# The projection's weight in one tensor with the transposed input, the input's halves in another order, and later turns in the fifth product

## What was changed

The weight and the transposed input lie side by side in one DRAM tensor and in one SBUF tensor of 128 x (128 + 4096); the first of the three loads brings the weight and chunks 0 and 1 together (4608 bytes per partition, before 512 and 4096 bytes in two loads). Four loads become three, and one semaphore goes. The residual is written over the same columns as before. Chunks 3 to 7 of the input are halved ahead of tiles 1, 2, 3, 4 and 6 (before: 0, 0, 0, 2 and 4). `NORM_TURN` goes from 5 to 6. The 512-byte pad moves, so the tensors between it and the weight's old place lie 1024 bytes per partition lower.

```diff
-X_SPLIT = [0, 0, 0, 0, 0, 0, 2, 4]
+X_SPLIT = [0, 0, 0, 1, 2, 3, 4, 6]
...
-TURN, NORM_TURN = 8, 5
+TURN, NORM_TURN = 8, 6
...
-        w_first = sbuf("w_first", [D, D])
-
-        sbuf("pad", [D, D])
...
-        w[FIRST] = w_first[:]
...
-        resid = sbuf("resid", [D, N])
+        sbuf("pad", [D, D])
+
+
+        input_and_weight = sbuf("input", [D, D + N])
+        w[FIRST] = input_and_weight[:, 0:D]
+        resid = input_and_weight[:, D:D + N]
...
             def load_x(piece):
-                of_piece = bass.ds(sum(X_PIECES[:piece]) * CHUNK, X_PIECES[piece] * CHUNK)
-                sp.dma_start(resid[:, of_piece], x_turned[:, of_piece]).then_inc(x_loaded[piece], 16)
+                columns = slice(D + sum(X_PIECES[:piece]) * CHUNK if piece else 0, D + sum(X_PIECES[:piece + 1]) * CHUNK)
+                sp.dma_start(input_and_weight[:, columns], x_turned[:, columns]).then_inc(x_loaded[piece], 16)
...
-            sp.dma_start(w_first[:], first).then_inc(first_loaded, 16)
             for piece in range(len(X_PIECES)):
                 load_x(piece)
...
-                pe.wait_ge(first_loaded, 16)
+                pe.wait_ge(x_loaded[0], 16)
                 pe.wait_ge(x_loaded[piece_of(c)], 16)
```

More of the change, by code:

```diff
@@ L266, in place_banks, with gnn_kernel @@
             holder[s.bank] = i
-def gnn_kernel(nc, adj, x_turned, x_nodes, first, constants, out):
+def gnn_kernel(nc, adj, x_turned, x_nodes, constants, out):
     plan = Plan()
@@ L319, in gnn_kernel @@
         x_loaded = [sem(f"x_loaded{i}") for i in range(len(X_PIECES))]
-        first_loaded = sem("first_loaded")
         consts_loaded = sem("consts_loaded")
@@ L448, in load_x @@
             def load_x(piece):
-                of_piece = bass.ds(sum(X_PIECES[:piece]) * CHUNK, X_PIECES[piece] * CHUNK)
-                sp.dma_start(resid[:, of_piece], x_turned[:, of_piece]).then_inc(x_loaded[piece], 16)
+                columns = slice(D + sum(X_PIECES[:piece]) * CHUNK if piece else 0, D + sum(X_PIECES[:piece + 1]) * CHUNK)
+                sp.dma_start(input_and_weight[:, columns], x_turned[:, columns]).then_inc(x_loaded[piece], 16)
             def load_residual():
                 sp.wait_ge(x_projected, CHUNKS)
-                sp.dma_start(resid[:], x_nodes).then_inc(residual_loaded, 16)
+                sp.dma_start(resid, x_nodes).then_inc(residual_loaded, 16)
             def load(t):
@@ L913 @@
     adj = put("adj_dram", adj.transpose(0, 2, 4, 3, 1).reshape(CHUNKS, CHUNKS, D, IN_BAND * TILE))
-    x_turned = put("x_turned_dram", _np.asarray(inputs["x"]).T)
+    x_turned = put("x_turned_dram", _np.concatenate([_np.asarray(inputs[_NAMES[FIRST]]),
+                                                     _np.asarray(inputs["x"]).T], axis=1))
     x_nodes = put("x_dram", _np.asarray(inputs["x"]).reshape(N // D, D, D).transpose(1, 0, 2).reshape(D, N))
-    first = put("first_dram", inputs[_NAMES[FIRST]])
     columns = [_np.asarray(inputs[_NAMES[k]]) for k in WEIGHTS]
@@ L922 @@
     out = nc.dram_tensor("out_dram", (CHUNKS, D, CHUNK), F32, kind="ExternalOutput").ap()
-    gnn_kernel(nc, adj, x_turned, x_nodes, first, constants, out)
+    gnn_kernel(nc, adj, x_turned, x_nodes, constants, out)
     r = _run(nc, [arrays], core_ids=[0])
```

## The program it belongs to

```python
a = lambda t: leaky_relu(t, 0.01)
def mlp(x, W1, b1, W2, b2, W3, b3):
    return a(a(a(x @ W1 + b1) @ W2 + b2) @ W3 + b3)
u = x                                   # x: 4096 x 128, adj: 4096 x 4096, float32
for _ in range(3):
    v = mlp(adj @ u, *uv)               # products 0, 2, 4
    u = mlp(adj @ v, *vu)               # products 1, 3 (the third one is not needed)
x = layernorm(x + v)
out = layernorm(x + adj @ (x @ weight)) # product 5
```

## The kernel as it stood

| what | before |
|---|---|
| time, median of 3 | 1169.3 us |
| profiled execution, its own time | 1169.6 us |
| span of that execution | 1167.7 us |
| PE busy | 1150.3 us (99%) |
| DVE busy | 742.9 us (64%) |
| ACT busy | 707.1 us (61%) |
| DMA | 281.42 MB, mean 241 GB/s |
| granted TensorE clock | 1.00 in every slice |
| ACT `high` of a tile (line 499), mean | 1053 ns |
| ACT `p_high` of a chunk of the input (line 503), one | 0.60 us |
| DVE `p_low` of a chunk of the input (line 635), one | 0.69 us |

### Profiler output for the unedited kernel

One profiled execution on the slowest core, in us unless ns is written; L12 is line 12 of the kernel. 1 busy time (PEld: TensorE's weight loads), 2 busy tenths in 40 slices (PEclk: granted clock), 3 DMA queues, 4 the chain that ended last, 5 costly groups with the idle time before them and its releaser, 6 DMA issues. The chain is left out here.

```text
span 1167.7 us, 13986 instructions
## 1 busy us (share of the span) xinstructions
PE 1150.3 (99%) x5296; PEld 958.1 (82%) x5296; DVE 742.9 (64%) x871; ACT 707.1 (61%) x883; POOL 4.2 (0%) x12
## 2 busy tenths in 40 slices
PE   7999999999999999999999999999999999999997
PEld 6788888888888888888888888888887788888886
DVE  6976545554765454775564486554558875449997
ACT  6876544555675444765554486554567865458785
POOL 0000000000000000000000000000000000000000
PEclk9999999999999999999999999999999999999999
DMA  9987665645845566666653585655657564458894
GB/s 352 401 329 264 231 242 216 252 156 188 342 180 196 201 256 248 231 242 248 216 192 144 210 322 203 226 182 214 246 188 287 216 239 169 190 196 358 337 351 178
DMA packets 39361, 281.42 MB, mean 241 GB/s; under 512 B 4416, under 2 KB 4800, under 8 KB 5632
## 3 DMA queue, kind: packets, MB, share of 16 engines
q1 hardware_dynamic: 38736, 278.69, 63.4%
q0 software_dynamic: 560, 1.84, 0.4%
HBM read 278.41 MB, written 2.10 MB: 240 GB/s over the span
## 5 line engine op out<-in xcount | busy, mean ns | idle before, releaser
L630 DVE TENSOR_TENSOR low<-raw,high 128x1024 fp32r<-128x1024 f32 x522 | 609.0, 1217 | 42.4 <-ACT high L499 42.1
L872 PE MATMUL acc<-high,p_low 128*128 128x512 f32 x1544 | 604.2, 391 | 3.2 <-DVE low L630 3.2
L872 PE MATMUL acc<-high,p_high 128*128 128x512 f32 x1544 | 599.3, 388 | 0.0
L872 PE MATMUL acc<-low,p_high 128*128 128x512 f32 x1544 | 599.2, 388 | 0.0
L499 ACT ACTIVATE high<-raw 128x1024 fp32r<-128x1024 f32 x522 | 523.3, 1053 | 89.4 <-PE acc L872 56.2
L872 PEld LDWEIGHTS acc<-high,p_low 128*128 128x128 f32 x1544 | 290.1, 188 | 63.8 <-DVE low L630 6.0
L872 PEld LDWEIGHTS acc<-low,p_high 128*128 128x128 f32 x1544 | 289.9, 188 | 59.7
L872 PEld LDWEIGHTS acc<-high,p_high 128*128 128x128 f32 x1544 | 290.1, 188 | 57.8
L672 DVE TENSOR_TENSOR h_low<-h,h_high 128x512 fp32r<-128x512 f32 x40 | 27.7, 692 | 130.5 <-ACT h L535 130.5
L667 DVE TENSOR_TENSOR h<-acc,part 128x512 f32<-128x512 f32 (+1 forms) x37 | 24.9, 672 | 103.9 <-issue 63.9
L534 ACT ACTIVATE h_high<-h,consts 128x512 fp32r<-128x512 f32 x28 | 20.2, 721 | 107.8 <-DVE h L667 107.8
(11 more groups left out here) (53 smaller groups left out, 292.5 us busy)
## 6 DMA issues: line engine op xcount, KB each, us to landing
raw<-adj_dram SPq DMA_DIRECT2D x261, 1024.0 KB, 5.1
resid<-x_dram SPq DMA_DIRECT2D x1, 2048.0 KB, 11.6
out_dram<-part POOLq DMA_DIRECT2D x7, 256.0 KB, 5.1
resid<-x_turned_dram SPq DMA_DIRECT2D x2, 512.0 KB, 4.9
resid<-x_turned_dram SPq DMA_DIRECT2D x1, 1024.0 KB, 7.3
consts<-consts_dram SPq DMA_DIRECT2D x1, 464.0 KB, 7.1
out_dram<-part SPq DMA_DIRECT2D x2, 128.0 KB, 1.7
w_first<-first_dram SPq DMA_DIRECT2D x1, 64.0 KB, 1.8
```

The source lines that it names most:

```text
L630: nc.vector.tensor_tensor(low[t % SLOTS][:], raw_of(t), high[t % SLOTS][:].bitcast(F32), ALU.subtract).then_inc(low_ready, 1)
L872: done = nc.tensor.matmul(bank[:, into], p[parity][:, at:at + D], a[slot][:, columns], start=(n == s.opens and j == 0 and m == 0), stop=(n ...
```

## Expected

TensorE was taken to bound the kernel nearly everywhere, so only its idle time could be won. The sum was 1169.3 - 1.0 (start) - 2.9 (waits at the turns) = 1165.4 us, in a range of 1164.3 to 1167.6 us.

## Measured

Change in run time: -0.2%.

| what | before | after |
|---|---|---|
| median of 22 runs each | 1170.85 us (1168.33 to 1173.76) | 1168.05 us (1165.65 to 1171.26) |
| ratio | | 0.998, 95% interval 0.9972 to 0.9988 |
| profiled execution, its own time | 1169.6 us | 1167.68 us |
| its span | 1167.7 us | 1165.9 us |
| PE busy | 1150.3 us | 1151.3 us |

By the ratio the kernel is faster by 0.2%, that is 2.3 us of 1170.85, with an interval from 1.4 to 3.3 us; the two medians lie 2.8 us apart. The median before of 3 runs was 1169.3 us; over 22 runs it is 1170.85 us, so the level itself lies 1.5 us higher than the prediction took it.

A forecast was written before the change was run, and what follows sets the result against it.

The forecast's parts named there:

- The start: TensorE's wait for the first low tile and the input's first load: of 1.5 us, about 1.0 us kept at the seventh tile.
- The waits at the turns: Fifth product: two turns waited 2.9 us in all for ScalarE's second layer; both waits expected gone, 2.9 us.
- a spacing of 7 visits for both turns: Fifth product, ScalarE: second layer stood behind the previous chunk's normalization at the same visit; one visit later the normalization falls behind.
- The price on VectorE: Layer norm's VectorE work comes one visit later, ahead of lower_first, not the finishing sum; should still reach layer 2 in time.
- The feared loss of 0.7 us in each of eight chunks: Strongest way to the other side: later layer norm delays low part or low tiles on VectorE, taking back 5.6 us: 1171.0 us.
- The later waits for low tiles: TensorE's later waits for low tiles, 3.2 us in all, stay but for the first.
- The level: Whole kernel before the change: 1169.3 us, the time from which the forecast's gains were subtracted.

## Review

### Why the prediction was wrong

The forecast was 1165.4 us, 3.9 us below 1169.3, in a range of 1164.3 to 1167.6. Measured were 1168.05 us and a ratio of 0.998, 2.3 us. The direction was right, the size was not, and the time lies above the range. The main cause of the measured gain is the fifth product's turn, one visit later: alone it gave a ratio of 0.9982 (0.9973 to 0.9991) and 2.14 us between two fixed matmuls around the second to fourth turns. The new start alone (joined load, other order of the halves, shifted tensors) gave 0.9996 (0.9986 to 1.0006).

- **The start, forecast at 1.0 us kept: the step that failed.** The forecast took the lead of TensorE at its seventh visit as final; it was even larger there (1.43 us). But the trace before already showed the DMA engines at 99 to 100% and 393 to 406 GB/s from 34 to 54 us, and ScalarE waiting 5.4 us for loads between 16 and 54 us. An early start there only meets the loads sooner: ScalarE's wait became 7.1 us, and the lead fell from 1.43 us at the seventh visit to 0.12 us at 53 us. With half the bytes in those loads, the changed kernel's head start on the old one of 3.20 us was still 2.54 us at 53 us and at 889 us; with full loads, one of 3.07 us (new start with the old turn against old start with the later turn) turned into -0.47 us. The times of the new start alone would still allow a kept 1.0 us (a ratio of 0.9991); the timelines do not bear it out, as the two executions traced with the new start and full loads were 0.12 us ahead and 0.62 us behind at 53 us.
- **The waits at the turns, forecast at 2.9 us: right in kind, too large by 0.7 us.** The waits fell from 2.9 to 0.5 us, and the two fixed matmuls came 2.16 us closer. The profile shows what stayed. ScalarE and TensorE in the kernel before, then in the kernel after, around the second turn of that product:

```profile
892.06 1.64 ACT L572 ACTIVATE resid<-h,shift,rstd 128x128 f32<-128x128 f32 x4
893.73 0.63 ACT L580 ACTIVATE p_high<-resid 128x512 fp32r<-128x512 f32 x1
...
895.21 0.67 ACT L543 ACTIVATE h<-layer,consts 128x512 f32<-128x512 f32 x1
...
895.93 1.16 PE L821 MATMUL proj<-consts,h 128*128 128x128 f32 x8 [1.66 <-ACT h L543]
```

```profile
891.13 0.50 PE L789 MATMUL layer<-h_low,w_high_uv_W 128*128 128x512 f32 x1 [0.24 <-DVE h_low L671]
...
893.29 1.64 ACT L571 ACTIVATE input<-h,shift,rstd 128x128 f32<-128x128 f32 x4
894.96 0.63 ACT L579 ACTIVATE p_high<-input 128x512 fp32r<-128x512 f32 x1
895.50 0.67 ACT L542 ACTIVATE h<-layer,consts 128x512 f32<-128x512 f32 x1
...
896.22 1.16 PE L820 MATMUL proj<-consts,h 128*128 128x128 f32 x8 [0.49 <-ACT h L542]
```

  The normalization (line 571) still stands ahead of the second layer (line 542) in ScalarE's queue. The forecast took a spacing of 7 visits for both turns; the plan in the code puts these two chunks 8 apart (starts 576 and 584), so the later normalization (start + 11) falls on the very visit of the second layer (584 + 3) and goes first. Only the extra visit of room helped, 1.66 to 0.49 us. The other wait was at the fourth turn (start 598, 7 visits behind 591). In the kernel before:

```profile
918.44 0.63 ACT L580 ACTIVATE p_high<-resid 128x512 fp32r<-128x512 f32 x1
918.97 0.67 ACT L543 ACTIVATE h<-layer,consts 128x512 f32<-128x512 f32 x1
...
919.70 1.16 PE L821 MATMUL proj<-consts,h 128*128 128x128 f32 x8 [1.24 <-ACT h L543]
```

  In the kernel after:

```profile
915.24 0.67 ACT L542 ACTIVATE h<-layer,consts 128x512 f32<-128x512 f32 x1
...
917.01 1.65 ACT L571 ACTIVATE input<-h,shift,rstd 128x128 f32<-128x128 f32 x4 [0.16 <-DVE shift L722]
918.70 0.63 ACT L579 ACTIVATE p_high<-input 128x512 fp32r<-128x512 f32 x1
918.92 1.05 PE L820 MATMUL proj<-consts,h 128*128 128x128 f32 x8
```

  There the normalization did fall behind, and the wait of 1.24 us went wholly.
- **The price on VectorE, forecast as none.** There was a small one. Between the two chunks 8 visits apart the layer norm's measuring now stands ahead of the finishing sum (line 666), between those 7 apart right ahead of the instruction that makes `h_low` (line 671), the low part that layer 2 waits for. The matmul on `h_low` was late by about 0.2 us at 891.13 and at 914.48 us, and not at 903.12 us. The feared loss of 0.7 us in each of eight chunks did not come.
- **The later waits for low tiles, forecast to stay.** In the last product the profiled run lost 0.5 us of its lead in such waits, of which there were 1.4 us before and 1.8 us after from 1000 us on. With the later turn alone they were 2.0 us, with the new start alone 1.7 us, one execution each. Whether any of it belongs to the change was not tested; the times of the half with the turn alone leave 2.1 us standing.
- **The level.** 1169.3 us came from 3 runs; the median of 22 was 1170.85 us, which by itself moved the measured time 1.5 us up. A gain of 3.9 us on that level would have been 1166.95 us and within the range; so would the measured gain of 2.3 us on the level of 1169.3 us, at 1167.0 us. The time left the range because both came together: 1.6 us too little gain and a level 1.5 us higher, and the second is luck of a median of 3.

### What to carry to other kernels

A head start is kept only if everything that feeds the engine can also come earlier: before adding the gain at the first instruction to the sum, look for the next stretch where the DMA engines have hardly a gap (99 to 100% busy from 34 to 54 us in the kernel before) and ask whether the lead can survive it. When work is placed by counting steps, take the real distance between the two pieces for each pair, since a distance of 8 and one of 7 decided here which instruction stood first in a queue. To find where a gain went, compare the start of the same matmul in two traces; waits alone name the last link only.

### What the runs showed of the hardware

The projection's first matmuls run at half the later rate, and for how long differs between executions of the same code. They start 0.21 us apart at first and 0.11 us apart later, so the first eight of the kernel after took 1.84 us (from 4.89 to 6.73 us) and later chunks 0.89 us. The change of rate falls on the first entry of the granted clock in each trace, which is 1.00 (2.4 GHz). The views print 1.00 ahead of that entry as well, but there the trace has none; the doubled spacing is what the lower level (1.2 GHz) would give. TensorE had done nothing but this projection until then.

| kernel | first matmul | first entry of the clock | matmuls at the slow rate | first visit |
|---|---|---|---|---|
| before | 5.78 us | 9.31 us | 16 | 15.95 us |
| old start, later turn | 5.46 us | 10.44 us | 23 | 16.32 us |
| old start, light loads | 5.83 us | 12.01 us | 29 | 17.27 us |
| after | 4.89 us | 9.79 us | 23 | 14.37 us |
| new start, old turn | 4.69 us | 7.66 us | 14 | 13.24 us |
| new start, light loads | 5.00 us | 9.06 us | 19 | 14.07 us |

Within the first three rows, and within the last three, the code is the same up to the first visit. The Trainium skill, page "TensorE: Matmul & The Clock Gate", Part 1, says that the number of matmuls at the cold rate differs from run to run of one kernel; the counts here, 16 to 29 and 14 to 23, agree with that. A lead read at the first visit therefore holds more than 1 us of chance. As an estimate, each microsecond at half rate costs half a microsecond: freed of that, the leads at the first visit are 1.58 + 0.24 = 1.8 us (before and after), 3.07 - 1.39 = 1.7 us (old start with later turn against new start with old turn) and 3.20 - 1.48 = 1.7 us (the two with light loads, that is, with half the bytes in the loads of tiles 8 to 39), which is what the new start itself gives there.

In both kernels with the new start and full loads the thirteenth load of the matrix landed 4.1 and 4.4 us after the twelfth, with the old start 2.4 and 2.6 us, although it was issued earlier (38.9 and 39.3 against 40.1 and 40.2 us). The cause is open. It is this load that ScalarE waited for at 45.7 us.
